# A transformer block on eight cores: the next tile's statistics, normalising and transpose placed later in the first three feed-forward tiles, and the last pair's down weights in buffers of their own

### What does this kernel compute?

```python
q, k, v = x @ w_q, x @ w_k, x @ w_v            # one head, 128 wide
A = softmax(q @ k.T / sqrt(128))
x = layernorm(x + ((A @ v) * head_dim_mask) @ w_o)
gate = silu(bitlinear(x, w_gate)); up = bitlinear(x, w_up)    # 1024 -> 4096
x = layernorm(x + bitlinear(gate * up, w_down))               # 4096 -> 1024
# bitlinear(x, w): x rounded to 127 steps of its row's largest value,
# w rounded to -1, 0, 1 times its mean absolute value
```

### What was edited?

In tiles 0 to 2 `pre_stats` of the next tile stands after block 1 instead of 0, `pre_quant` after block 3 instead of 1, GpSimd's `rstd` ahead of block 2's chunks instead of block 1's, and SP's `turn_x` at block 5 instead of 3. For pair 13 seven buffers `rlast` at 0 to 56 KB take the place of the ring: quarters 0 and 1 are issued when the last up matmuls are done (`ud`), ahead of quarter 6 of pair 12, and quarters 2 to 6 behind `turn_h(31)` without a wait. In all pairs VectorE's first half adds product 1 first (into cc[2]) and product 2 after it; product 3 then waits for the first of these additions, product 4 for the second, and ScalarE's copy of product 3 for the second.

```diff
--- before.py
+++ after.py
@@ -181,6 +181,7 @@
 SEMS += ["xl%d" % i for i in range(NX)]
 SEMS += ["od%d" % i for i in range(NX)]
 SEMS += ["tt", "tw0", "tw1", "tw2", "dw", "dp", "dc", "zb", "sS", "dl0", "dl1", "dl2"]
+SEMS += ["dz%d" % i for i in range(7)]
 SEMS += ["tq0", "tq1", "th0", "th1"]
 
 KB = 1024
@@ -242,6 +243,7 @@
     ring = at("ring", 64, [P, NRG, 16, 512], F8)
     ss = [at("ss%d" % i, 168 + 4 * i if i < 3 else 88, [P, 16, P], F16) for i in range(4)]
     cc = [at("cc%d" % i, (92, 94, 202)[i], [P, 512], F32) for i in range(3)]
+    rlast = at("rlast", 0, [P, 7, 16, 512], F8)
     tb = at("tb", 168, [P, 3, 4, 1024], F8)
     hq31 = at("hq31", 96, [P, NOC, P], F16)
 
@@ -360,6 +362,12 @@
                 sy.wait_ge(sm["dp"], q - NRG + 1)
             sy.dma_start(out=ring[:, q % NRG, :, :], in_=dq[QSRC[q % 7]]
                          ).then_inc(sm["dl%d" % (q % NRG)], 16)
+
+        def last_quarters(ks):
+
+            for k in ks:
+                sy.dma_start(out=rlast[:, k, :, :], in_=dq[QSRC[k]]
+                             ).then_inc(sm["dz%d" % k], 16)
 
         def plain_quarters():
 
@@ -448,14 +456,15 @@
                     g = (t - NPL - 2) // 2
                     for q in range(3):
                         quarter(7 * g + q + (3 if t % 2 else 0))
-                if ob == (3 if t < 3 else 6) and t + 1 < NT:
+                if ob == (5 if t < 3 else 6) and t + 1 < NT:
                     turn_x(t + 1)
+            if t == NT - 1:
+                sy.wait_ge(sm["ud"], NOB * NT)
+                last_quarters((0, 1))
             if t >= NPL + 3 and t % 2:
                 quarter(7 * ((t - NPL - 2) // 2) + 6)
-        quarter(7 * (NPR - 1))
         turn_h(NT - 1)
-        for q in range(1, 7):
-            quarter(7 * (NPR - 1) + q)
+        last_quarters(range(2, 7))
         for u in range(NT - 4, NT):
             store(u)
         for i in range(NX):
@@ -526,7 +535,7 @@
                     rstd((1, 0))
         for t in range(3):
             for ob in range(NOB):
-                if ob == 1:
+                if ob == 2:
                     rstd((1, t + 1))
                 for i in FFN_CH.get(t * NOB + ob, []):
                     w_shift(i)
@@ -766,10 +775,11 @@
             y_scale(NPL + 2 * g)
             v.wait_ge(sm["vst"], n_st[0])
             v.wait_ge(sm["dc"], 2 * g + 1)
+            v.wait_ge(sm["dp"], 7 * g + 2)
+            add(cc[2][:], ps_y[:, 1, :], cc[0][:])
+            z_half(NPL + 2 * g, 0, cc[2][:])
             v.wait_ge(sm["dp"], 7 * g + 3)
             add(cc[1][:], ps_y[:, 0, :], cc[0][:])
-            add(cc[0][:], ps_y[:, 1, :], cc[0][:])
-            z_half(NPL + 2 * g, 0, cc[0][:])
 
         def quarters_second(g):
 
@@ -777,6 +787,7 @@
             y_scale(t + 1)
             v.wait_ge(sm["vst"], n_st[0])
             v.wait_ge(sm["dp"], 7 * g + 5)
+            v.wait_ge(sm["z2"], 2 * NPL + 4 * g + 1)
             add(cc[2][:], ps_y[:, 0, :], cc[1][:])
             v.wait_ge(sm["dc"], 2 * g + 2)
             add(cc[1][:], cc[1][:], cc[0][:])
@@ -881,14 +892,14 @@
                     post_stats(t - LAG - 1)
                 if g >= 1 and t % 2 == 0 and ob in (2, 5):
                     post_out(t - 4 if ob == 2 else t - 3)
-                if ob == (0 if t < 3 else 2) and t + 1 < NT:
+                if ob == (1 if t < 3 else 2) and t + 1 < NT:
                     pre_stats(t + 1)
                 if ob == 5 and t == 3:
                     row_inv(NQB - 1)
                     v.wait_ge(sm["vst"], n_st[0])
                 if ob == 3 and LAG + 1 <= t < LAG + 1 + NPL:
                     post_out(t - LAG - 1)
-                if ob == (1 if t < 3 else 4) and t + 1 < NT:
+                if ob == (3 if t < 3 else 4) and t + 1 < NT:
                     pre_quant(t + 1)
                 z = t * NOB + ob - (2 * NOB + 5)
                 if 0 <= z < 4 * NOB and z % NOB < 4:
@@ -962,7 +973,10 @@
         def keep_product(g, k):
 
             s.wait_ge(sm["dp"], 7 * g + (1, 4)[k])
-            s.wait_ge(sm["z2"], 2 * NPL + 4 * g + (-2, 1)[k] if g or k else 2 * NPL)
+            if k == 0:
+                s.wait_ge(sm["z2"], 2 * NPL + 4 * g - 2 if g else 2 * NPL)
+            else:
+                s.wait_ge(sm["zb"], 7 * g + 2)
             s.copy(cc[0][:], ps_y[:, k, :]).then_inc(sm["dc"], 1)
 
         for sb in range(NQB):
@@ -1163,9 +1177,14 @@
 
         def product(g, k, lhs, bank):
             q = 7 * g + k
-            pe.wait_ge(sm["dl%d" % (q % NRG)], 16 * (q // NRG + 1))
+            if g < NPR - 1:
+                w = ring[:, q % NRG, :, :]
+                pe.wait_ge(sm["dl%d" % (q % NRG)], 16 * (q // NRG + 1))
+            else:
+                w = rlast[:, k, :, :]
+                pe.wait_ge(sm["dz%d" % k], 16)
             for oc in range(16):
-                i = pe.matmul(ps_y[:, bank, :], lhs[:, oc, :], ring[:, q % NRG, oc, :],
+                i = pe.matmul(ps_y[:, bank, :], lhs[:, oc, :], w[:, oc, :],
                               start=(oc == 0), stop=(oc == 15))
             i.then_inc(sm["dp"], 1)
 
@@ -1184,8 +1203,9 @@
 
         def down_second(g):
             b = hqT[:, 1, :, :] if g < NPR - 1 else hq31
+            pe.wait_ge(sm["zb"], 7 * g + 1)
+            product(g, 3, ss[0], 1)
             pe.wait_ge(sm["zb"], 7 * g + 2)
-            product(g, 3, ss[0], 1)
             pe.wait_ge(sm["sS"], 4 * g + 3)
             product(g, 4, ss[2], 0)
             pe.wait_ge(sm["sS"], 4 * g + 4)
```

### What does the profiler show before the change?

One profiled execution on the slowest core, in us unless ns is written; L12 is line 12 of the kernel. 1 busy time (PEld: TensorE's weight loads), 2 busy tenths in 40 slices (PEclk: granted clock), 3 DMA queues, 4 the chain that ended last, 5 costly groups with the idle time before them and its releaser, 6 DMA issues.

```text
span 1710.5 us, 23893 instructions; the slowest of 8 cores (1704.9 to 1710.5 us)
## 1 busy us (share of the span) xinstructions
PE 1657.9 (97%) x7524; PEld 841.0 (49%) x7524; DVE 1253.1 (73%) x2094; ACT 473.8 (28%) x630; POOL 187.4 (11%) x204
## 2 busy tenths in 40 slices
PE   6999999999899999999999999999999999999995
PEld 4776667654344444444444444444444444444442
DVE  2488787847778887777777868787877777777754
ACT  1377788784411111111111111111111111111110
POOL 1000299134200000000000000000000000000000
PEclk9999999999999999999999999999999999999998
DMA  9999199978543346566575655555555556565655
GB/s 298 317 277 302 55 276 316 322 217 248 137 128 81 81 135 143 166 145 168 146 163 154 163 152 155 137 147 154 130 154 136 154 133 166 151 158 157 150 119 186
DMA packets 231721, 298.31 MB, mean 174 GB/s; under 512 B 176432, under 2 KB 186672, under 8 KB 218032
## 3 DMA queue, kind: packets, MB, share of 16 engines
q1 hardware_dynamic: 229728, 278.45, 60.3%
q0 software_dynamic: 1872, 18.35, 3.4%
HBM read 230.69 MB, written 24.12 MB: 149 GB/s over the span
## 4 chain that ended last, share of the span: by engine, by line
PE 89%; DVE 4%; issue 2%; DMA 2%; ACT 1%; SPq 0%; POOL 0%; DVEq 0%; POOLq 0%; ACTq 0%
PE ps_a L1218 24%; PE ps_a L1211 23%; PE ps_y L1168 19%; PE ps_m L1021 4%; PE ps_y L1159 3%; PE ps_a L1125 3%; PE ps_a L1127 3%; PE ps_y L1102 3%; PE ps_y L1108 3%; DMA ring<-dq 1%; PE ps_a L1074 1%; DMA xts<-xT 1%; DVE h L805 1%; PE ps_a L1084 1%; PE ps_m L1043 1%
## 5 line engine op out<-in xcount | busy, mean ns | idle before, releaser
L1218 PE MATMUL ps_a<-wu,xq 128*128 128x512 fp8e4 x2048 | 484.6, 379 | 8.8 <-DVE h L805 8.6
L1211 PE MATMUL ps_a<-wg,xq 128*128 128x512 fp8e4 x2048 | 485.0, 380 | 0.0
L998 ACT ACTIVATE sg<-ps_a,sgu 128x512 f32<-128x512 f32 x256 | 175.8, 687 | 926.2 <-PE ps_a L1211 905.3
L1218 PEld LDWEIGHTS ps_a<-wu,xq 128*128 128x128 f16 x2048 | 199.3, 98 | 254.5 <-issue 17.5
L1211 PEld LDWEIGHTS ps_a<-wg,xq 128*128 128x128 f16 x2048 | 198.2, 98 | 243.7 <-issue 10.1
L805 DVE TENSOR_TENSOR h<-sg,ps_a 128x512 f32<-128x512 f32 x256 | 175.2, 684 | 184.1 <-PE ps_a L1218 177.3
L578 DVE TENSOR_REDUCE mpar<-ps_m 128x1 f32<-128x512 f32 x256 | 170.3, 687 | 81.0 <-PE ps_m L1021 79.1
L1168 PE MATMUL ps_y<-ring,ss 128*128 128x512 fp8e4 x896 | 198.0, 379 | 1.8 <-DVE cc L760 1.8
L808 DVE TENSOR_REDUCE hmx<-h 128x1 f32<-128x512 f32 x256 | 175.7, 686 | 26.8 <-DVE h L805 0.5
L491 POOL TENSOR_TENSOR rst<-vep,mhalf 128x1 f32<-128x1 f32 x64 | 35.1, 548 | 1256.6 <-DVE vep L640 1256.6
L1168 PE MATMUL ps_y<-ring,hqT 128*128 128x512 fp8e4 x656 | 148.3, 383 | 6.3 <-DMA ring<-dq 5.2
(11 more groups left out here) (106 smaller groups left out, 1348.0 us busy)
## 6 DMA issues: line engine op xcount, KB each, us to landing
ring<-dq SPq DMA_DIRECT2D x98, 1024.0 KB, 6.5
wst<-wdT SPq DMA_DIRECT2D x64, 512.0 KB, 8.9
wst<-wgT SPq DMA_DIRECT2D x48, 512.0 KB, 8.3
wst<-wuT SPq DMA_DIRECT2D x48, 512.0 KB, 7.5
xb<-x SPq DMA_DIRECT2D x32, 512.0 KB, 4.9
out<-xb SPq DMA_DIRECT2D x32, 512.0 KB, 3.0
xts<-xT POOLq DMA_DIRECT2D x7, 2048.0 KB, 16.9
keep<-wgT SPq DMA_DIRECT2D x8, 512.0 KB, 12.5
```

The lines of the kernel that those rows point to most:

```text
L998: s.activation(sg[:, k % 2, :], ps_a[:, k % 2, :], ACTF.Silu, bias=0.0, scale=sgu[:, t % 4, 0:1]).then_inc(sm["sil"], 1)
L1211: i = pe.matmul(ps_a[:, k % 2, :], xq[:, t % 2, ic, :], wg8[:, ic, ob * 512:(ob + 1) * 512], start=(ic == 0), stop=(ic == NHC - 1))
L1218: i = pe.matmul(ps_a[:, 2 + k % 2, :], xq[:, t % 2, ic, :], wu8[:, ic, ob * 512:(ob + 1) * 512], start=(ic == 0), stop=(ic == NHC - 1))
```

### How long did it take before?

| | |
|---|---|
| median of 3 runs | 1710.99 us (1710.78 to 1711.27) |
| the profiled execution | 1712.03 us |
| its span on the slowest core (core 6) | 1710.5 us |
| spans of the eight cores | 1704.9 to 1710.5 us |
| granted TensorE clock, each core | 0.994 |
| TensorE busy (matmuls) | 1657.9 us, 97% |
| VectorE, ScalarE, GpSimd busy | 1253.1, 473.8, 187.4 us |
| chain that ended last | TensorE 89%, VectorE 4%, issue 2%, DMA 2%, ScalarE 1% |

### What did the forecast say?

The slowest core bounds the kernel, TensorE busy nearly throughout, so only its idles can give time. Front 8.0 plus core 2's tail 5.8, less 1.0 for the clock, took span 1710.5 to 1696.2, median 1696.7 us; range 1692 to 1702.

### Faster or slower?

The kernel now needs 0.78% less time.

The changed kernel takes **1697.85 us** (median of 4 runs, 1697.17 to 1698.77), the kernel before 1711.13 beside it on the same chip (1710.78 to 1711.48): a ratio of 0.9922, 95% interval 0.991 to 0.9935, or 13.3 us less. The forecast was 1696.7, 14.3 less. Executions in which some cores ran at a lower granted clock throughout (five of the experiments', of 1724.0 to 1950.12 us) are left out of every time given here.

What follows compares the result with a forecast made beforehand.

Steps and rivals of the forecast that it cites:

- The three waits for h: Tiles 0 to 2: waits of `up` for VectorE's product h, with slow matmuls behind one, go: 9.6 us.
- Rival (a): Tiles 0 to 2: the stall moves instead of going, front gives 3 instead of 8 us: 1702; chance 0.13.
- The wait for tile 1's transpose: Start of tile 1: TensorE newly waits 1.65 us, bounds 0 and 5, for the transpose behind one more load.
- the price of the clock behind it: Behind the wait ahead of tile 1: no clock fall charged; the only one taken, 1.7 us, was at the end.
- 5.2 was named as a sign: Front: the stretch from tile 1 to tile 2 was to be 5.2 us shorter.
- Quarter 6 of pair 12: Last pair: this quarter, behind 2 MB, lands at 1660.0, a new wait of 2.0 us, bounds 0 and 2.5.
- The clock in the tail: Last pair: one clock fall of 1.7 us after two new idles, 0.7 covering p3's wait: +1.0 us.
- The rest of the tail: Last pair: p0 keeps 1.2 us, p3 0.85; p1 and p6 don't wait for weights; quarters 3.2 us apart, over 3.5 wrong.
- In steady pairs the new order of additions costs nothing: Pairs before the last: no cost, as a whole block of `gate` and `up` stands between first and second half.
- The sum: Whole kernel: core 2 slowest, 13.8 us gained, clock +1.0: span 1696.2, 14.3 less; median 1696.7 us.
- (b): Tail still bound by transfers, late transpose, p2 starts at 1674, gain 4 of 9 us: 1701; chance 0.15.
- (d): Transposes behind bulk loads need 11.7 us or more, tiles 1 and 2 and the tail late: 1715; chance 0.04.

Runs made afterwards that it cites:

- experiment 1: Kernel before with only the moves in tiles 0 to 2 (statistics, normalising, power, transpose later), tail as before: 1701.75 us, ratio 0.9946.
- experiment 8: Changed kernel with the next tile's normalising behind block 2 instead of 3 in tiles 0 to 2: 1700.68 us, ratio 0.9942.
- Experiments 4 and 5: Changed kernel with SP's transpose of tile 1 at block 3 (4: 1698.16 us) or at block 6 (5: 1699.78 us) instead of block 5.
- experiment 3: Changed kernel with the old order of VectorE's additions, product 3 waiting for both: 1698.6 us, ratio 0.9926.
- experiment 7: Changed kernel with quarters 0 and 1 of the last pair issued behind quarter 6 of pair 12, still in the ring: 1699.28 us, ratio 0.9933.
- experiments 6 and 9: 6: changed kernel, quarter 6 of pair 12 issued first, in an eighth buffer: 1694.31 us; 9: also tile 1's transpose at SP's block 3: 1693.64 us.
- experiment 5: Changed kernel with SP's transpose of tile 1 at block 6 instead of 5: 1699.78 us, ratio 0.9938.
- experiment 2: Kernel before with only the tail's part (seven buffers, SP's new order, new order of additions): 1706.93 us, ratio 0.9974.
- experiment 10: Kernel before with only the new order of VectorE's additions and their waits: 1709.2 us, ratio 0.9992.

### Why was the prediction right, and where not?

**The three waits for h: right.** 9.6 us were to go, by two blocks of room instead of one. They went on all cores (10.9 on core 2, where slow matmuls had followed the idle in tile 2 as well), experiment 1 has them alone, and experiment 8 shows that one block less brings waits of about 1.2 back. The room was narrow as said: 0.2 us to spare was forecast in tiles 0 and 1 and 0.9 in tile 2; on core 1 it was 0.34 in tile 0 (normalising from 395.30 to 401.26, h at 401.93, `up` at 402.27), 1.0 in tile 1, where the normalising took 5.28 and not the 5.91 charged, and 1.2 in tile 2. Rival (a), a stall that only moves, is ruled out.

**The wait for tile 1's transpose: right in cause and place, 1.65 forecast, 0 to 2.2 measured.** Experiments 4 and 5 show that what stands ahead of it in SP's queue sets it. The working had the size of that queue wrong: it speaks of over 6 MB, twelve loads, ahead of this transpose before, and the trace has seven loads of 0.5 MB not yet landed at its issue on core 6, 3.5 MB, which is also what 330 GB/s carry in 11.7 us (3.9 MB). The step taken from it, one load more and so about 1.6 us later, did not need the total and held. **The step that failed here is the price of the clock behind it:** the forecast kept one fall of the clock for the tail and none for the front. On the two slowest cores the waits of 1.98 and 2.05 were followed by 1.68 us of slow matmuls. The front's loss there is 3.8 and not 1.65, its gain 5.8 and not 8.0, and on these two cores tile 1 is only 3.6 us shorter, where 5.2 was named as a sign. Where the fall stays away, as on all cores of experiment 1, the front leaves 0.2 to 1.8 us and the metric falls by 9.4. The reason given for no fall, that the idle of 2.75 in tile 2 had left no slow matmul, was read on core 6; on core 2, from whose span the forecast goes out, 1.3 us of slow matmuls followed the same idle.

**Quarter 6 of pair 12: right in the wait and its cause, 2.0 forecast, 2.5 on the last core (2.38 and the 0.16).** The working had it land 12.1 us after the first of three issues; it landed at 1653.5, 12.5 after 1641.01. On core 2 it was 10.6, on others up to a wait of 3.13. The price by rows, 3.2 a quarter, thus was a good middle, but the wait ran from 0.5 to 3.1, beyond the upper bound of 2.5, and on cores 2 and 6, the two that the working went by, it was 0.5. An estimate from the fit in the Trainium skill, DMA: Bandwidth & Descriptors, section on the anatomy of one DMA, would have had it there 9.2 us after the first issue, ahead of its product, with no wait; the trace doesn't agree on any core, as it took 10.6 to 13.3.

**The clock in the tail: right in number, one slow product, and not in place.** It came at product 6 of pair 12, behind the single idle of 2.38, not at p0 where the two idles would have added up; 1.63 us against the 1.7 charged. The 0.7 of it that was to cover p3's wait was not there, as p3 comes four products later and kept its 0.76.

**The rest of the tail: right in its waits.** p1 and p6 have no wait for weights; p0's 1.05 is the same; p3 has 0.76 + 0.16 for the 0.85 forecast, and experiment 3 shows that it would be 1.91 without the new additions. Quarters 2 to 6 landed 2.8 to 2.9 us apart for the 3.2 charged, but for the first two, 3.8 apart (3.3 to 4.5 by core), more than the 3.5 that the forecast had named as a sign against it; all were there ahead of their products.

**"In steady pairs the new order of additions costs nothing": missed by 0.3 in the good direction.** One wait of `up` for h of 0.37 goes with the new order (experiment 3).

**The sum.** Forecast for the last core: 1.65 left in front, and 2.1 + 1.2 + 0.85 + 1.0 at the end, a span of 1696.2. Measured on core 1: 3.8, and 2.5 + 1.6 + 1.2 + 0.9, a span of 1696.9. The front was put 2.2 us too low, the end 1.1. Three things not priced made up for most of that: core 2, from whose span the forecast goes out, had lost 1.3 us more in front before than the 9.6 read on core 6; core 1 began the feed-forward part 1.0 us earlier (at 379.8) than core 2 had before (380.8), which no part of the change explains; and the stretch between was 0.3 shorter. So the number is nearer than its terms, by luck. The forecast went by naming one core as the last; which one it is depends on two landings that vary by core, and the last one is a core that got both badly. The metric moved by 13.3, single cores by 8.0 to 19.8.

**The rivals.** (b), a tail bound by transfers, has its mechanism in experiment 7: the transpose lands after 13.4 and p2 waits. In experiments 6 and 9 there are traces of it, waits of p2 of 0.2 to 0.6 us on some cores. (d), transposes behind bulk loads, decided from 12 us on; in tile 1 it was 8.4, and it is the direction in which experiment 5 goes.

What stays open is why the same three quarters take 10.6 us on one core and 13.3 on another. The kept traces show a direction: in each of the eight kernels in which quarter 6 and quarters 0 and 1 go out ahead of h's transpose, experiment 7 left aside, the four cores that reached the place earliest, counted from their own starts, had the third quarter 10.6 to 11.8 us after the first issue on the mean, the four later ones 12.1 to 13.1. No run took that apart.

### What carries over to other kernels?

When transfers are put into space that has come free, the first of them should be the one that is wanted first, and if it needs a buffer more to go out early, it is worth the buffer: the same three quarters gave 1694.3 us in this way, 1697.9 with the wanted one last, and 1699.3 with it first but held back by its old buffer. A DMA that a stage waits for pays for every load issued ahead of it in its queue, so an edit that moves it later is priced by what it moves past, not by the time at which its input is ready. And when a stall common to all cores is turned into waits for transfers, forecast the worst core and not the mean one: each wait with its spread, and a fall of the clock behind each, which was 1.3 to 1.9 us here behind most idles and up to 3.1 behind those of 3.4 and more. The mean over the cores beside the slowest one tells what an edit did from what the landings did.

### What did the runs show of the hardware?

**The clock behind an idle.** Every idle of TensorE over 0.3 us from 376 us on, in all twelve profiled executions and on all their cores, with the groups in which the matmuls right behind it were slow:

```
idle of TensorE, us    how many    followed by slow matmuls
0.3  to 1.95              498          0
1.95 to 2.3                13          3   (1.98, 2.03, 2.05)
2.3  to 2.7                12         10
2.7  to 2.8                26         11
2.8  to 3.3                12          9
3.3  to 3.6                29         28
over 3.6                   18         18
```

The loss is not in proportion: it is 1.3 to 1.9 us in 68 of the 79 cases, with idles from 1.98 to 5.3 us; the other eleven, 2.2 to 3.1 us, all stand behind idles of 3.4 us or more. The row from 2.7 to 2.8 is nearly all one place, `up` of block 4 in tile 2, with the same idle and the same work ahead: slow behind it on one core of eight in the kernel before, on four in experiment 2, on five in experiment 10. So a trace in which such an idle cost nothing, as the earlier trace rows on core 6, doesn't show that it costs nothing.

**A transpose in a queue of loads** lands behind them. Tile 1's landed 0.9 to 1.3 us after the last load issued ahead of it, on every core of all twelve executions. From its issue that was 3.7 to 4.5 us where two loads of 0.5 MB had not yet landed, 5.9 to 8.0 with four, 11.0 to 12.8 with seven. The one of tile 31's h took 7.5 to 12.3 us, and 12.3 to 14.6 in experiment 7, where three loads of 1 MB had gone out right ahead of it. A transpose also holds SP itself, 1.2 us when little stands ahead, 5.8 to 8.8 at the end, 8.6 to 11.2 in experiment 7, and so delays every issue behind it.
